# Last attention of a four-layer block: clamp folded into later operations, two of four score tiles summed on TensorE

**Profile.** How to read it: one execution, slowest core, us unless ns; L and a number is a source line. 1 busy time by engine, 2 the same in 40 slices (tenths; PEclk the granted TensorE clock), 3 DMA queues, 4 the chain that set the end, 5 groups by cost and what they waited for, 6 DMA issues and landing times. The chain is left out here.

```text
span 9434.6 us, 128268 instructions
## 1 busy us (share of the span) xinstructions
PE 7355.3 (78%) x50772; PEld 3341.1 (35%) x50964; DVE 5658.5 (60%) x7314; ACT 4141.2 (44%) x7813; POOL 2018.3 (21%) x2182
## 2 busy tenths in 40 slices
PE   5778777787777877778777787877877777787777
PEld 2333333343333433334333343333333333333333
DVE  4574665746657466573755747557475574755647
ACT  3434444344443444444444444444444543445434
POOL 1131221312113031130311313113131130312203
PEclk8888888888888888888888888888888888888889
DMA  2110011100111001110010100101101011010110
GB/s 58 15 25 10 16 19 15 25 10 16 19 24 17 9 16 21 21 17 9 17 23 20 18 10 15 25 17 18 15 11 25 17 18 15 15 20 17 19 15 18
DMA packets 154615, 172.31 MB, mean 18 GB/s; under 512 B 27992, under 2 KB 151064, under 8 KB 151416
## 3 DMA queue, kind: packets, MB, share of 16 engines
q1 hardware_dynamic: 153976, 163.55, 9.6%
HBM read 47.42 MB, written 4.19 MB: 5 GB/s over the span
## 5 line engine op out<-in xcount | busy, mean ns | idle before, releaser
L1600 ACT ACTIVATE B<-psum 128x512 f32<-128x512 f32 (+3 forms) x4096 | 1878.4, 519 | 1943.1 <-PE psum L562 705.2
L1041 DVE TENSOR_REDUCE neg_maxes<-psum 128x2 f32<-128x1024 f32 (+3 forms) x2048 | 1995.8, 1020 | 925.0 <-PE psum L525 421.4
L461 PE MATMUL psum<-B,wall 128*128 128x512 f32 (+3 forms) x4264 | 1672.1, 540 | 812.9 <-POOL B L2008 314.5
L461 PEld LDWEIGHTS psum<-B,wall 128*128 128x128 f32 (+1 forms) x4264 | 790.6, 233 | 1482.8 <-issue 563.7
L587 PE MATMUL psum<-B,V 128*18 128x512 f32 (+3 forms) x8192 | 1024.8, 575 | 16.9 <-ACT B L1600 16.9
L1968 POOL TENSOR_TENSOR B<-B 128x512 f32<-128x512 f32 x512 | 645.2, 1268 | 1005.6 <-DVE B L1363 1005.6
L1921 POOL CAST peak_parts<-peakT 16x128 bf16<-16x128 f32 x256 | 71.6, 280 | 3488.6 <-DVE peakT L1052 3488.6
L560 PE MATMUL psum<-Q,K 51*128 51x512 bf16 (+3 forms) x2048 | 544.9, 331 | 64.2 <-ACT B L1600 36.9
L461 PE MATMUL psum<-B,Q 128*128 128x512 f32 x1024 | 562.0, 677 | 36.8 <-DVE wT L1409 36.8
L522 PE MATMUL psum<-K,Q 48*128 48x128 bf16 (+3 forms) x2048 | 441.6, 344 | 179.5 <-DVE neg_maxes L1041 91.8
L1031 DVE TENSOR_TENSOR B<-B 128x512 f32<-128x512 f32 x128 | 88.1, 689 | 687.3 <-ACT B L1613 687.3
(11 more groups left out here) (342 smaller groups left out, 12467.0 us busy)
## 6 DMA issues: line engine op xcount, KB each, us to landing
Q<-qp SPq DMA_DIRECT2D x588, 64.0 KB
K<-kp SPq DMA_DIRECT2D x588, 64.0 KB
Q<-in_w SPq DMA_DIRECT2D x16, 2048.0 KB, 7.3
Q<-B SPq DMA_DIRECT2D x192, 64.0 KB
Q<-peak_parts SPq DMA_DIRECT2D x768, 4.0 KB
K<-B SPq DMA_DIRECT2D x96, 64.0 KB
K<-pair SPq DMA_DIRECT2D x96, 64.0 KB
N<-in_x SPq DMA_DIRECT2D x17, 256.0 KB, 3.3
```

The costliest lines, as they stand in the source:

```text
L461: return te.matmul(dst, lhsT, rhs, start=first, stop=last)
L1041: v.tensor_reduce(neg_maxes[:, :].rearrange("p (g f x) -> p g f x", g=GROUPS, f=2)[:, g, :, k], ring(n)[:, :, 0:w], AX.X, ALU.max, negate= ...
L1600: fn(prob[:, u % 2, j, lo:T], second_bank(m)[:, lo:T], ACT.Exp).then_inc(exped, 1)
```

**Starting point.**

| | us |
|---|---|
| device time, median of 3 runs (9407.58 to 9455.68) | 9452.29 |
| the profiled execution: its own time / the span of its trace | 9436.42 / 9434.6 |
| busy: TensorE / VectorE / ScalarE / GpSimd | 7355.3 / 5658.5 / 4141.2 / 2018.3 |
| mean granted TensorE clock (1 is full speed) | 0.857 |
| second batch: first product of tile 0 on VectorE starts | 1168.14 |
| second batch: `mixture` of tile 3 on VectorE starts | 1223.52 |
| second batch: `l0_copies` start, after 0.63 us of waiting | 1232.09 |
| exponential of one tile on ScalarE (L1822) | 1.06 |
| GpSimd's two products, then their sum, of one tile | 3.77, 2.34 |

**Task.**

```python
q = (x @ Wq.T).reshape(b, n, H, D, 2).transpose(0, 1, 4, 2, 3).reshape(b, n, 2 * H, D) * scale   # H = 16, D = 4
k = (x @ Wk.T).reshape(b, n, H, D, 2).transpose(0, 1, 4, 2, 3).reshape(b, n, 2 * H, D)
v = (x @ Wv.T).reshape(b, n, H, 2 * D).transpose(0, 2, 1, 3)
att = jnp.einsum('bnqd,bnkd->bnqk', q, k)            # 32 x 32 scores per token
att = jnp.nan_to_num(att)                            # infinities become the largest finite numbers
att = jax.nn.softmax(att.astype(jnp.float32), axis=-1)
att6 = att.reshape(b, n, 2, H, 2, H)
att2 = att6[:, :, 0, :, 0, :] - lam * att6[:, :, 1, :, 1, :]
out = jnp.einsum('bnah,bhnd->bnad', att2, v)
out = _rmsnorm(out) * (1.0 - LAMBDA_INIT)
```

**Change tried.** The clamp of the 1024 scores is dropped: the maxima are clamped instead (32 numbers), and the subtraction becomes one operation that takes the larger of the score and the lowest finite number and then subtracts the maximum. ScalarE applies a rectifier to the negated differences before the exponential. In tiles 2 and 3 VectorE no longer adds: TensorE sums VectorE's two products and GpSimd's half with six identity matmuls of 512 columns into the scores' banks. VectorE makes those two products one `mixture` earlier (`products_for_pe`), in buffers of their own; GpSimd's half of tile 3 has buffers of its own too. The orders of all four engines are rewritten around this, and the 8 filler matmuls after the head sums (`idle(7, 8)`) are gone.

```diff
@@ -311,6 +311,12 @@ 
+        SUMMED_ON_PE = (2, 3)
+        first_product = lambda k: scratch(2 * (k % 2), 2)
+        two_of = lambda at: B[:, at:at + 2, :].rearrange("p a t -> p (a t)")
+        exps_of = lambda k: (6, 4)[k % 2]
+        others_of = lambda k: 12 if k == NT - 1 else 8
+
         block = ctx.enter_context(nc.Block())
 
 
@@ -931,16 +937,30 @@
                 wait_for(te, "a_f3_b")
                 did(dense3(512 + 2048, lambda k: B[:, 12 + k, :], 4, 1, (0,)), "p_f3_y")
                 x_turned("next")
-                for k in range(NT - 1):
+                def sum_products(k):
+
+                    wait_for(te, f"v_a3_d{k - 1}", f"v_a3_p{k}0")
+                    for src, ready in ((first_product(k), None), (two_of(exps_of(k)), f"v_a3_p{k}1"), (two_of(others_of(k)), f"g_a3_{k}")):
+                        if ready:
+                            wait_for(te, ready)
+                        for half in range(2):
+                            ins = mm(ps[4 + half][:], W("ident"), src[:, half * T:half * T + T], ready is None, ready == f"g_a3_{k}")
+                    did(ins, f"p_a3_s{k}")
+
+                def sum_heads(k):
                     wait_for(te, f"v_a3_w{k}", f"g_a3_w{k}")
                     for h in range(H):
                         ins = mm(ps[1][:, k * P:(k + 1) * P], W("ident"), by_head[:, h, :], h == 0, h == H - 1)
                     did(ins, f"p_a3_w{k}")
-                    if k == 0:
-                        x_mean("next")
-                    elif k == 1:
-                        x_var("next")
-                idle(7, 8)
+
+                sum_heads(0)
+                x_mean("next")
+                sum_products(2)
+                sum_heads(1)
+                x_var("next")
+                sum_products(3)
+                sum_heads(2)
+                wait_for(te, f"v_a3_d{NT - 1}")
                 l0_products("next")
                 r1_var("next")
                 turn_back(lambda k: tok[:, k, :], ps[3], "p_a3_oT", "v_a3_o")
@@ -1441,6 +1461,7 @@
                 scores = psum[:, 4:6, :].rearrange("p a t -> p (a t)")
                 s3 = sb("s3", [P, 32])
                 shares = ps[3][:, 0:32]
+                tops = ps[3][:, 32 + H * H:64 + H * H]
                 second_part = ps[3][:, 32:32 + H * H]
                 exps = lambda k: (6, 4)[k % 2]
 
@@ -1450,20 +1471,28 @@
                         did(tt(square(dst), q3[:, k, d].unsqueeze(2).to_broadcast([P, 32, 32]),
                                k3_[:, k, d].unsqueeze(1).to_broadcast([P, 32, 32]), ALU.mult))
                     e = exps(k)
-                    own()
-                    product(0, scores)
-                    product(1, two(e))
-                    own()
-                    did(tt(scores, scores, two(e), ALU.add))
-                    wait_for(v, f"g_a3_{k}")
-                    own()
-                    did(tt(scores, scores, two(8), ALU.add), f"v_a3_s{k}")
-                    own()
-                    did(v.tensor_scalar(scores, scores, FLT_MAX, -FLT_MAX, ALU.min, ALU.max))
-                    own()
-                    did(v.tensor_reduce(s3[:, :], square(scores), AX.X, ALU.max))
-                    own()
-                    did(tt(sq(e), square(scores), s3[:, :].unsqueeze(2).to_broadcast([P, 32, 32]), ALU.subtract), f"v_a3_d{k}")
+                    if k in SUMMED_ON_PE:
+                        wait_for(v, f"p_a3_s{k}")
+                    else:
+                        own()
+                        product(0, scores)
+                        product(1, two(e))
+                        own()
+                        did(tt(scores, scores, two(e), ALU.add))
+                        wait_for(v, f"g_a3_{k}")
+                        own()
+                        did(tt(scores, scores, two(8), ALU.add), f"v_a3_s{k}")
+                        own()
+
+                    if k:
+                        wait_for(v, "a_f3_b")
+                    m = tops if k else s3[:, :]
+                    did(v.tensor_reduce(m, square(scores), AX.X, ALU.max))
+                    own()
+                    did(v.tensor_scalar(s3[:, :], m, FLT_MAX, -FLT_MAX, ALU.min, ALU.max))
+                    own()
+                    did(v.scalar_tensor_tensor(sq(e), square(scores), -FLT_MAX, s3[:, :].unsqueeze(2).to_broadcast([P, 32, 32]),
+                                               ALU.max, ALU.subtract), f"v_a3_d{k}")
 
                 def mixture(k):
 
@@ -1503,13 +1532,25 @@
                            pair[:, 0, 0:G * H].rearrange("p (a h) -> p h a", a=G).unsqueeze(3).to_broadcast([P, H, G, D]),
                            v3[:, k].rearrange("p d h -> p h d").unsqueeze(2).to_broadcast([P, H, G, D]), ALU.mult), f"v_a3_w{k}")
 
+                def products_for_pe(k):
+                    own()
+                    for d, dst in enumerate((first_product(k), two(exps(k)))):
+                        did(tt(square(dst), q3[:, k, d].unsqueeze(2).to_broadcast([P, 32, 32]),
+                               k3_[:, k, d].unsqueeze(1).to_broadcast([P, 32, 32]), ALU.mult), f"v_a3_p{k}{d}")
+
                 weights(0)
-                for k in range(NT):
-                    if k + 1 < NT:
-                        weights(k + 1)
-                    mixture(k)
-                    if k < NT - 1:
-                        (x_copy, x_center, x_scale)[k]("next")
+                weights(1)
+                mixture(0)
+                x_copy("next")
+                products_for_pe(2)
+                mixture(1)
+                x_center("next")
+                products_for_pe(3)
+                weights(2)
+                x_scale("next")
+                mixture(2)
+                weights(3)
+                mixture(3)
                 own()
                 wait_for(v, "a_a3_oo")
                 did(v.tensor_reduce(B[:, 6, 0:NT * H], B[:, 8, :].rearrange("p (q d) -> p q d", d=D), AX.X, ALU.add), "v_a3_ss")
@@ -1819,7 +1860,9 @@
                 def weights(k):
                     wait_for(sc, f"v_a3_d{k}")
                     e = (6, 4)[k % 2]
-                    did(fn(B[:, e:e + 2, :], B[:, e:e + 2, :], ACT.Exp), f"a_a3_e{k}")
+                    did(fn(B[:, e:e + 2, :], B[:, e:e + 2, :], ACT.Relu, scale=-1.0))
+                    own()
+                    did(fn(B[:, e:e + 2, :], B[:, e:e + 2, :], ACT.Exp, scale=-1.0), f"a_a3_e{k}")
 
                 for k in range(4):
                     if k == 0:
@@ -1831,13 +1874,13 @@
                     did(fn(B[:, dst, :], ps[bank][:], ACT.Copy), name)
                 weights(0)
                 relus("b", 1)
-                for k in range(1, NT):
-                    weights(k)
-                    if k == 2:
-                        x_square("next")
+                weights(1)
+                x_square("next")
+                weights(2)
                 x_rstd("next")
                 r1_square("next")
-                wait_for(sc, f"p_a3_w{NT - 2}", f"v_a3_s{NT - 1}")
+                weights(3)
+                wait_for(sc, f"p_a3_w{NT - 2}", f"p_a3_s{NT - 1}")
                 own()
                 did(fn(B[:, 8, 0:(NT - 1) * P], ps[1][:, 0:(NT - 1) * P], ACT.Square))
                 wait_for(sc, f"v_a3_w{NT - 1}")
@@ -1985,13 +2028,16 @@
                 two = lambda s: B[:, s:s + 2, :].rearrange("p a t -> p (a t)")
 
                 def products(k):
-                    if k:
+                    at = others_of(k)
+                    if k == NT - 1:
+                        wait_for(g, "p_f3_y")
+                    elif k:
                         wait_for(g, f"v_a3_s{k - 1}")
                     for d in (2, 3):
-                        did(tt(two(4 + 2 * d).rearrange("p (r s) -> p r s", r=32),
+                        did(tt(two(at + 2 * (d - 2)).rearrange("p (r s) -> p r s", r=32),
                                q3[:, k, d].unsqueeze(2).to_broadcast([P, 32, 32]), k3_[:, k, d].unsqueeze(1).to_broadcast([P, 32, 32]), ALU.mult))
                     own()
-                    did(tt(two(8), two(8), two(10), ALU.add), f"g_a3_{k}")
+                    did(tt(two(at), two(at), two(at + 2), ALU.add), f"g_a3_{k}")
 
                 def weighted(k):
 
@@ -2011,9 +2057,10 @@
 
                 products(0)
                 products(1)
-                for k in range(NT):
-                    if k + 2 < NT:
-                        products(k + 2)
+                products(2)
+                weighted(0)
+                products(3)
+                for k in range(1, NT):
                     weighted(k)
                 head("next")
                 pool.steps["g_total"] = pool.n
```

**Predicted.** VectorE was taken to bound the changed stretch: some 10 us less work per batch, mostly returned as waits, leaving about 0.9 us, 14 us over 16 batches. Forecast 9,438 us, range 9,385 to 9,495.

**Effect.** The kernel now needs 0.99% less time.

The time fell from 9452.29 us to 9352.58 us (medians of five runs each, 9338.94 to 9359.1 after). The ratio is 0.9901 with a 95% interval of 0.9883 to 0.9920, so the gain is some 75 to 110 us.

A forecast was written before the change was run, and what follows sets the result against it.

The forecast's parts named there:

- VectorE's work: VectorE in the last attention: four clamps and four additions of 1.23 us removed per batch, 9.9 us in all.
- The four small clamps: VectorE, clamps added on the maxima: about 0.25 us each, four per batch.
- the new subtraction: VectorE, subtraction of the maximum from the scores: slightly longer, by about 0.06 us each.
- The scaling: VectorE's multiplication at L1160: falls from 2.09 us beside GpSimd's work to 0.7 us where GpSimd is idle.
- The waits: VectorE in the last attention, following TensorE's new order: about 2, 2, 3.7 and 2.2 us, returning most of the saving.
- The first head sum: TensorE's first sum of six matmuls: 6.7 us at half clock after idling; VectorE waits about 2 us for it.
- The second head sum: TensorE's next sum of six matmuls, needed by the next batch's scaling: near 3.9 us at full clock.
- the feared slower time: Strongest way to the other side: that sum still takes 6.7 us, everything behind comes 2.7 us later, about 9,480 us.
- The last mixture: VectorE, end of the last attention: starts about 0.2 us earlier.
- The 0.7 us behind it: Behind the last mixture: the earlier projections remove some 0.7 us of wait.
- 0.9 us per batch remain, 14 us over 16 batches: Net gain per batch after work saved and waits returned, counted over 16 batches: 14 us.

**Why the prediction was wrong.**

The prediction summed about 10 us less work for VectorE in each last attention, gave 9.9 us of it back as waits, kept 0.9 us per batch, and came to 9,438 us with a range from 9,385 to 9,495 us. Measured were 9352.58 us. Work and waits were the right terms for the last attention; the waits came out too large there, and the rest of the batch, which it held fixed, gave more than half of the gain.

- **VectorE's work: right.** Eight operations of 1.23 us went in each batch, 9.9 us. The four small clamps cost 0.73 + 3 x 0.19 = 1.3 us, about as forecast, and the new subtraction nothing (1225 ns against 1224; 0.06 us more was forecast). The scaling fell from 2.09 to 0.69 us. The Trainium skill, "SBUF — State Buffer", Terms, says that VectorE and GpSimd share a pair of ports that one of them holds for a whole instruction; the trace agrees, as the 2.09 us stood beside a GpSimd product of 2.64 us and the 0.69 us beside an idle GpSimd.
- **The waits: mis-sized.** Forecast were 2, 2, 3.7 and 2.2 us; measured 1.10, 1.54, 3.65 and 2.21 us, in sum 8.5 us. The first head sum was taken at its old 6.7 us; it took 5.4 us, since TensorE's clock rose earlier in it (granted 0.62 in the mean of its first 3.3 us, 0.50 before the change). The second head sum ran at full clock, as the forecast had it, so the feared slower time did not come. The last mixture starts 1.75 us earlier, where 0.2 us was forecast. The 0.7 us behind it came as said (8.57 to 7.88 us from the last mixture to the copies). Over the last attention this makes 2.5 us per batch, 41 us in all.
- **The step that failed most: "0.9 us per batch remain, 14 us over 16 batches".** The 0.9 us were 2.5 us. And the step multiplied the gain in the last attention by 16 and held all else fixed. All else was not fixed: in the profiled executions the next batch's first attention went from 119.06 to 115.82 us in the mean, with no instruction of it changed, while the tail between the two grew by 0.46 us. (The first attention runs from the addition that closes a batch to the first residual addition of the next.) That is 2.8 of the 5.4 us per batch by which these executions differ, more than half of the gain.

The main cause of the measured outcome is thus double. The last attention is 2.5 us shorter, and for that the clamp is enough: alone it gave 3.4 us there, and the sums on TensorE with their new orders, alone, gave 1.6 us. Both together give less than the clamp alone, as the sums and their orders bring the 8.5 us of VectorE's waits, of which the clamp alone has none. The rest came from TensorE's granted clock in the next first attention, which the change moved by arriving at another time. Behind the second batch, from 90 to 110 us into that attention, the clock was 0.70 and 0.61 before (118.9 us) and 0.83 and 1.00 after (114.8 us); eight of 15 batches before took 118.8 us or more, two of 15 after. A pure delay of 1.2 us put at the end of the changed attention, 19 us in 16 batches, cost almost all of the gain: the ratio to the kernel before went from 0.9901 to 0.9988, and in the profiled execution 13 of 15 first attentions went back to 117.7 to 123.5 us, at 0.50 to 0.67 of full clock over those 20 us. The 8 fillers that the change drops were not the reason: with them put back the ratio was 0.9922, within the noise of the change's own, and the first attention 114.4 to 114.9 us.

The Trainium skill, "TensorE: Matmul & The Clock Gate", Part 1, says that the chip's look at TensorE is free-running and does not start with the kernel, so that the point of a clock change depends on where the work falls in it. The traces agree: identical first attentions of the kernel before took 116.9 to 124.4 us, with the clock from 100 to 110 us into them at 1.00 in seven batches and at 0.50 to 0.67 in eight. Why a given batch falls on one or the other, and so whether another change here would meet the same luck, is not settled. The advantage of the whole change over the clamp half alone (0.9901 against 0.9959) cannot be credited to VectorE's saved additions, as its last attention is 0.9 us longer.

**What to carry to other kernels.**

Where TensorE bounds a later stage and its clock falls and rises within it, a change upstream can have two effects, as here: its own microseconds, and another arrival. Cut the loop's period at a few fixed instructions, compare the stretches that were not touched, with their granted clock, and put in a small pure delay: if it costs several times its length, the gain hangs on the clock. And measure the halves of a change apart: here the simpler half gained more in its own stretch than the whole.

**What the runs showed that was not expected.**

A clamp of 32 numbers from SBUF to SBUF took 731 ns in tile 0, the same clamp with its source in PSUM 192 ns in the other three tiles, with GpSimd at work beside tiles 0 and 1. A rise of 1.21 us in one stretch made the kernel slower by about 88 us by the medians (9352.58 to 9440.62 us, the kernel before at 9452.29 and 9451.47 us beside them), 5.5 us per batch; the same repeated operation behind the clamp half, which lengthened its stretch by 0.37 us, did not make it slower at all (ratios 0.9959 without it and 0.9913 with it).
